# Attention: output with queries on partitions, scaled per group, and 32-row products for the new values

## The chip, the cores and the metric

One core of a Trainium2 chip. The metric is the device time of one execution, in microseconds.

## What is computed

The whole program is an attention layer and three low-rank layers, each added to its input. The change is in the attention, for 64 sequences of 32 tokens with 8 key heads, 4 query heads to each, and 512 cached keys in 16 pages:

```python
scores = jnp.einsum('bqhd,bkhd->bhqk', q, k_all) * SCALE       # k_all: 512 cached keys, then 32 new ones
scores = jnp.where(valid[:, None, None, :], scores, -1e+30)
probs = jax.nn.softmax(scores, axis=-1)
o = jnp.einsum('bhqk,bkhd->bqhd', probs, v_all)
return jnp.einsum('bse,de->bsd', o.reshape(bsz, seqlen, HQ * D), Wo)
```

Everything is float32; the scores are three products of high and low parts in a shorter format (fp32r).

## The kernel before

Three stages run one after another: `project` (queries, keys, values, to memory), `attend`, and `finish` (output weights and the low-rank layers). `attend` is the one that changes.

Its unit of work is one key head of one sequence: the 32 tokens of its 4 query heads are 128 rows. There are 512 units; 4 units in a row (`HALF_HEADS`) are a group, 8 a sequence. Every engine runs the same loop over 16 units, each step written out by hand, with its own lags, so that at step n TensorE scores unit n, turns the probabilities of unit n-2 and weighs the values of unit n-3. The engines meet only through counting semaphores.

For each unit:
- SyncE has fetched the 16 pages of keys, the queries and the new keys into `kqraw`, two buffers by sequence; the next fetch into a buffer waits until the unit 8 back is split (`kq_lo_ready`). GpSimd gathers the value rows into `v`, also two buffers.
- ScalarE makes the high part (`split_high`, L723), VectorE the low part (`split_low`, L785), in a ring of four.
- `score` on TensorE (L842 to L844) writes two banks of PSUM; there are two such pairs, used in turn, so it waits for the mask of the unit two back.
- VectorE adds the mask and takes the maximum (`mask_scores`, L795), ScalarE takes exponentials and their sum (L732).
- VectorE inverts the sum (`invert_sum`, L804) and scales the 512 cached probabilities (L809) and the 32 new ones (L814), which it puts beside those of the other heads of the group.
- `turn_probs` (L858) turns four 128x128 tiles into a bank, ScalarE copies them to `probsT` (L739), and `weigh` (L882) multiplies: values stationary, probabilities moving, so that the output has the head dimension on partitions. The four heads of a group fill one bank; the two groups of a sequence have a bank each.
- Once per group the new probabilities of four heads are turned together (L865), copied (L745), and multiplied by the new values (`weigh_new`, L896). The new values of head h lie in rows 32h to 32h+31 of a 128-row tile that is zero elsewhere (filled once, L773), so each product has 128 rows. Two of the four products are in one step, two in the next.
- ScalarE copies the finished bank to `oT` (`group_out`, L753) and SyncE stores it (L631).

`ps` has 8 banks: 0 to 3 scores, 4 and 5 turned probabilities, 6 and 7 outputs.

## Time and profile before

| | us |
|---|---|
| median of 3 runs | 2473.03 (2472.97 to 2474.24) |
| profiled execution | 2477.89 |
| its span, first to last instruction | 2476.1 |
| attention, first to last score | 661.9 to 1867.1 |

| engine | busy us | share |
|---|---|---|
| PE (TensorE) | 2316.9 | 94% |
| PEld (its weight loads) | 2068.2 | 84% |
| DVE (VectorE) | 1751.5 | 71% |
| ACT (ScalarE) | 1646.7 | 67% |
| POOL (GpSimd) | 832.6 | 34% |

The span in 40 equal slices of 62 us, in tenths busy; attention is slices 11 to 30:

```profile
PE   8998888887399899999999999999996999999998
DVE  4277777777499799999999999999995322222222
ACT  4466667676299799999999999999995322222221
PEclk9999999999599999999999999999998999999999
```

Shares are averages over stages with different limits, so the attention has to be read by itself. A TensorE record is longer than the distance to the next record, as products are pipelined; the distance between starts is what a product costs. A float32 product is two records of the same line, one in the fp32r format or a turn is one. VectorE's and ScalarE's records overlap a little in the same way.

### The profile page before, as it was taken

To read this page: it belongs to the slowest core of one execution; us is meant where nothing else is said; L and a number is where in the kernel's file an instruction comes from. 1 tells how busy PE (TensorE), PEld (TensorE's weight loads), DVE (VectorE), ACT (ScalarE), POOL (GpSimd) and SP (SyncE) were. 2 spreads that over 40 slices of the span, in tenths; PEclk is the share of its full clock that TensorE was granted. 3 is DMA by queue.
4 is the path that set the end of the run, shared out by engine and by line. 5 is a ranking of instruction groups with operands and counts; after the bars stand their busy time and mean duration, and the time that the engine had idled before them with its cause. 6 is when DMAs were issued, how large, how long until landed. Compare 5 with 4: busy or idle time off the path is not lost. (4 is left out here: it accounts for less than half of the span.)

```text
span 2476.1 us, 53986 instructions
## 1 busy us (share of the span) xinstructions
PE 2316.9 (94%) x15264; PEld 2068.2 (84%) x15264; DVE 1751.5 (71%) x3873; ACT 1646.7 (67%) x4618; POOL 832.6 (34%) x824
## 2 busy tenths in 40 slices
PE   8998888887399899999999999999996999999998
PEld 7876666765299899999999999999995777777776
DVE  4277777777499799999999999999995322222222
ACT  4466667676299799999999999999995322222221
POOL 0022222222233233333333333333323344444543
PEclk9999999999599999999999999999998999999999
DMA  5233333333699888888888888898876433332331
GB/s 192 89 96 103 111 102 96 100 100 95 221 316 352 275 284 296 302 287 294 301 295 286 301 300 284 296 305 282 298 272 198 130 96 99 94 102 90 103 96 60
DMA packets 422285, 495.31 MB, mean 200 GB/s; under 512 B 39571, under 2 KB 342723, under 8 KB 419654
## 3 DMA queue, kind: packets, MB, share of 16 engines
q1 hardware_dynamic: 376454, 347.21, 42.5%
q0 software_dynamic: 45760, 147.31, 18.0%
q8 instruction: 25, 0.41, 0.1%
q14 instruction: 46, 0.38, 0.0%
HBM read 290.94 MB, written 88.08 MB: 153 GB/s over the span
## 5 line engine op out<-in xcount | busy, mean ns | idle before, releaser
L882 PE MATMUL banks<-a_probsT,a_v 128*128 128x128 f32 x4096 | 542.9, 276 | 6.7 <-ACT a_probsT L739 6.7
L882 PEld LDWEIGHTS banks<-a_probsT,a_v 128*128 128x128 f32 x4096 | 499.7, 192 | 6.9 <-issue 6.9
L785 DVE TENSOR_TENSOR a_kqlo<-a_kqraw,a_kqhi 128x672 fp32r<-128x672 f32 x512 | 437.3, 854 | 33.6 <-ACT a_kqhi L723 33.6
L705 POOL DMA_INDIRECT a_v<-in_v_rows,a_vrow_now x256 | 259.3, 1013 | 599.3 <-PE banks L896 537.1
L795 DVE CUSTOM_DVE_ANT_0 a_scores<-banks,a_mask 128x544 f32<-128x544 f32 x512 | 369.3, 721 | 72.9 <-PE banks L844 55.1
L723 ACT CAST a_kqhi<-a_kqraw 128x672 fp32r<-128x672 f32 x512 | 381.4, 745 | 34.7 <-DMA a_kqraw<-in_k_cacheT 26.5
L842 PE MATMUL banks<-a_kqhi 128*128 128x272 f32 x1024 | 339.9, 332 | 56.4 <-DVE a_kqlo L785 56.4
L732 ACT ACTIVATE a_probs<-a_scores,a_nmax 128x544 f32<-128x544 f32 x512 | 387.5, 757 | 5.3 <-DVE a_nmax L795 2.9
L739 ACT COPY a_probsT<-banks 128x512 f32<-128x512 f32 x512 | 301.7, 589 | 112.8 <-PE banks L858 112.4
L481 PE MATMUL banks<-p_wh,p_xh 128*128 128x512 f32 x768 | 306.7, 399 | 63.7 <-DVE p_by_sin L411 56.0
L858 PE MATMUL banks<-a_ident,a_probs 128*128 128x128 f32 x2048 | 308.3, 273 | 0.0
L481 PE MATMUL banks<-p_wh,p_xl 128*128 128x512 f32 x768 | 300.6, 391 | 0.0
L481 PE MATMUL banks<-p_wl,p_xh 128*128 128x512 f32 x768 | 300.0, 391 | 0.0
L1094 POOL DMA_INDIRECT f_down<-in_down,f_down_now x192 | 216.5, 1127 | 247.3 <-PE banks L1275 197.2
L844 PE MATMUL banks<-a_kqhi,a_kqlo 128*128 128x272 f32 x1024 | 298.5, 292 | 0.0
L246 POOL TENSOR_TENSOR p_rinv<-p_mean_sq,p_minus_half 128x8 f32<-128x8 f32 x80 | 137.4, 1718 | 475.7 <-DVE p_rotated L420 366.8
L843 PE MATMUL banks<-a_kqlo,a_kqhi 128*128 128x272 f32 x1024 | 295.4, 288 | 0.0
L298 ACT ACTIVATE banks<-banks,p_rinv 128x128 f32<-128x128 f32 x640 | 172.1, 358 | 150.6 <-POOL p_rinv L246 150.6
L809 DVE TENSOR_SCALAR a_probs<-a_probs,a_rsum 128x512 f32<-128x512 f32 x512 | 254.1, 496 | 0.0
L1233 PE MATMUL banks<-f_woh,f_oh 128*128 128x512 f32 x512 | 227.0, 443 | 23.7 <-DVE f_wol L1201 21.5
L858 PEld LDWEIGHTS banks<-a_ident,a_probs 128*128 128x128 f32 x2048 | 244.3, 140 | 0.1
L842 PEld LDWEIGHTS banks<-a_kqhi 128*128 128x128 f32 x1024 | 195.7, 191 | 57.3 <-issue 56.4
(119 smaller groups left out, 4250.0 us busy)
## 6 DMA issues: line engine op xcount, KB each, us to landing
a_kqraw<-a_kcache SPq DMA_DIRECT2D x880, 128.0 KB
q_scratch<-p_xstage SPq DMA_DIRECT2D x128, 256.0 KB, 2.8
a_kqraw<-q_scratch SPq DMA_DIRECT2D x64, 512.0 KB
o_scratch<-a_oT SPq DMA_DIRECT2D x128, 256.0 KB, 5.8
f_o_raw<-o_scratch SPq DMA_DIRECT2D x128, 256.0 KB, 2.9
a_kqraw<-in_k_cacheT SPq DMA_DIRECT2D x144, 128.0 KB
p_wraw<-in_w_all SPq DMA_DIRECT2D x12, 1024.0 KB, 5.5
v_scratch<-p_vout SPq DMA_DIRECT2D x32, 256.0 KB, 2.0
```

What stands on the lines that cost most here:

```text
L481: last = pe.matmul(ps[:, n % BANKS, :], x_part[:, t // X_TILES, kt, cols], w_part[:, c, kt, :], start=(kt == 0 and x_part is xh and w_part ...
L705: pool.indirect_dma_start(v[:, par, j, :], None, a["v_rows"], bass.IndirectOffsetOnAxis(ap=vrow_now[:, par, j:j + 1], axis=0))\
L723: act.copy(kqhi[:, n % RING, :].rearrange("d (j s) -> d j s", s=PSIZE), kqraw[:, par, :, n % HK, :])\
L732: act.activation(probs[:, n % SLOTS, :], scores[:, par, :], ACT.Exp, bias=nmax[:, par:par + 1], scale=-1.0, accum_out=sums[:, n % 4:n % 4 ...
L739: act.copy(probsT[:, par, :, :].rearrange("k j q -> k (j q)"), ps[:, turn_bank(n), :])\
L785: dve.tensor_tensor(kqlo[:, n % RING, :].rearrange("d (j s) -> d j s", s=PSIZE), kqraw[:, par, :, n % HK, :], kqhi[:, n % RING, :].bitcast ...
L795: dve.tensor_tensor_reduce(scores[:, par, :].rearrange("q (a k) -> q a k", a=2), ps[:, 2 * par:2 * par + 2, 0:HALF_KEYS], mask[:, (n // HK ...
L842: pe.matmul(out, kqhi[:, slot, q_cols], kqhi[:, slot, keys], start=True, stop=False)
L843: pe.matmul(out, kqhi[:, slot, q_cols], kqlo[:, slot, keys], start=False, stop=False)
L844: last = pe.matmul(out, kqlo[:, slot, q_cols], kqhi[:, slot, keys], start=False, stop=True)
L858: last = pe.transpose(ps[:, turn_bank(n), P * j:P * j + P], probs[:, n % SLOTS, P * j:P * j + P], ident[:, :])
L882: last = pe.matmul(ps[:, OUT_BANK + half, P * place:P * place + P], v[:, b_par, j, D * (n % HK):D * (n % HK) + D], probsT[:, par, j, :], s ...
```

## The change

- `weigh` swaps its operands: probabilities stationary, values moving. The output has the 128 query rows on partitions. Each head of a group has a bank of its own, banks 4 to 7, and both groups of a sequence use these four.
- Probabilities are no longer scaled. VectorE gathers the new probabilities of a group in one copy and inverts four sums in one operation (`gather_new`), multiplies the four output banks by the inverses into `o_out` (`normalize`, 7 steps after the unit), and turns the result in blocks of 32x32 into `oT` (`turn_out`, 2 steps later). `group_out` on ScalarE goes.
- The new values are in `v_new`, 32 rows to a head, with no zeros. `weigh_new` is four products of 32 rows each, head h on rows 32h to 32h+31 and into bank 4+h, all in one step.
- Scores have one pair of banks (0 and 1) instead of two; turned probabilities use banks 2 and 3. `score` now waits for the mask of the unit before. The turn of the new probabilities moves to the start of the next step, into bank 3, behind ScalarE's copy out of that bank.
- The output weights are laid out in memory in the order that the 32x32 turn gives.

```diff
-        SLOTS = 4
+        SLOTS = 2 * HALF_HEADS
-        OUT_BANK = 6
-        def turn_bank(n, new=False):
-            return 4 + (n + n // HALF_HEADS + new) % 2
+        OUT_BANK = 4
+        OUT_LAG = 7
+        out_banks = ps[:, OUT_BANK:OUT_BANK + HALF_HEADS, 0:D]
+        def turn_bank(n):
+            return 2 + n % 2
+        NEW_BANK = turn_bank(HALF_HEADS - 1)
...
-        v = sb("v", [P, 2, KEY_TILES, HK * D])
+        v = sb("v", [P, 2, GATHERS, HK * D])
+        v_new = sb("v_new", [P, 2, HALVES, D])
...
+                    sp.dma_start(v_new[rows, par, :, :], src[h]).then_inc(v_new_loaded[par], 16)
...
-            sp.wait_ge(zeroed, 1)
...
-                wait(act, new_scaled, u - SLOTS + 1)
-                wait(act, rsum_ready, u - 3)
+                if n % HALF_HEADS == 0:
+                    wait(act, new_gathered, group - 1)
+                    wait(act, rsum_ready, group - 1)
...
+                if (n - 6) % HALF_HEADS == HALF_HEADS - 1 and there(i, n - 6):
+                    new_turned_out(i, n - 6)
                 if there(i, n - 5):
                     turned_out(i, n - 5)
...
-                                         ps[:, 2 * par:2 * par + 2, 0:HALF_KEYS],
+                                         ps[:, 0:2, 0:HALF_KEYS],
...
+            def gather_new(i, n):
+                dve.wait_ge(probs_ready, u + 1)
+                wait(dve, new_turned, group - 1)
+                dve.tensor_copy(probs_new[:, g_par, :, :], probs[:, first:first + HALF_HEADS, CACHED:KEYS])\
+                   .then_inc(new_gathered, 1)
+                wait(dve, normalized, group - 1)
+                dve.reciprocal(rsum[:, g_par, :], sums[:, first:first + HALF_HEADS]).then_inc(rsum_ready, 1)
+            def normalize(i, n):
+                dve.wait_ge(group_done, group + 1)
+                dve.wait_ge(rsum_ready, group + 1)
+                wait(dve, oT_ready, group)
+                dve.tensor_tensor(o_out[:, :, :], out_banks,
+                                  rsum[:, g_par, :].unsqueeze(2).to_broadcast([P, HALF_HEADS, D]), ALU.mult)\
+                   .then_inc(normalized, 1)
+            def turn_out(i, n):
+                dve.wait_ge(normalized, group + 1)
+                wait(dve, o_stored[half], 16 * (2 * i + n // HK))
+                dve.transpose(oT[:, half, :], o_out[:, :, :].rearrange("q h d -> q (h d)")).then_inc(oT_ready, 1)
             def step(i, n):
+                if last_of_group(n - OUT_LAG) and there(i, n - OUT_LAG):
+                    normalize(i, n - OUT_LAG)
+                if last_of_group(n - OUT_LAG - 2) and there(i, n - OUT_LAG - 2):
+                    turn_out(i, n - OUT_LAG - 2)
                 if there(i, n - 3):
                     mask_scores(i, n - 3)
                 if there(i, n - 1):
                     split_low(i, n - 1)
+                if last_of_group(n - 4) and there(i, n - 4):
+                    gather_new(i, n - 4)
...
-                wait(pe, scores_masked, u - 1)
+                wait(pe, scores_masked, u)
-                    out = ps[:, 2 * par + part, 0:HALF_KEYS]
+                    out = ps[:, part, 0:HALF_KEYS]
...
+                pe.wait_ge(probs_ready, u + 1)
+                wait(pe, probsT_ready, u - 1)
+                if turn_bank(n) == NEW_BANK:
+                    wait(pe, probsT_new_ready, (PAIR // HALF_HEADS) * i + n // HALF_HEADS)
...
+            def turn_new(i, n):
+                pe.wait_ge(new_gathered, group + 1)
+                wait(pe, probsT_ready, u + 1)
+                pe.transpose(ps[:, NEW_BANK, 0:P], probs_new[:, (n // HALF_HEADS) % 2, :, :]
+                             .rearrange("q h s -> q (h s)"), ident[:, :]).then_inc(new_turned, 1)
-                    wait(pe, oT_ready, group - 1)
+                    wait(pe, normalized, group)
...
+                    last = pe.matmul(out_banks[:, place, :], probsT[:, par, j, :],
+                                     v[:, b_par, j, D * (n % HK):D * (n % HK) + D], start=(j == 0), stop=False)
...
+                for h in range(HALF_HEADS):
+                    rows = slice(SEQ * h, SEQ * h + SEQ)
+                    last = pe.matmul(out_banks[:, h, :], probsT_new[rows, half, :], v_new[rows, b_par, half, :],
+                                     start=False, stop=True)
+                last.then_inc(group_done, 1)
             def step(i, n):
+                place = (n - 3) % HALF_HEADS
+                if place == HALF_HEADS - 1 and there(i, n - 3):
+                    turn_new(i, n - 3)
                 if there(i, n):
                     score(i, n)
                 if there(i, n - 2):
                     turn_probs(i, n - 2)
                 if there(i, n - 3):
                     weigh(i, n - 3)
+                if place == HALF_HEADS - 1 and there(i, n - 3):
+                    weigh_new(i, n - 3)
...
-        "woT": L0_cond_Wo.T.reshape(HQ, D, HID).transpose(1, 0, 2),
+        "woT": L0_cond_Wo.T.reshape(HK, REP, DB, DV, HID).transpose(1, 3, 0, 2, 4).reshape(P, HQ, HID),
```

## Rows read from the trace of the kernel before

**Rows 1.** Window of attention (busy per engine, clock, DMA share, GB/s); its waits.

```profile
1400.00:1800.00 400.00, 400.00 (x3467) 400.00 (x3465) 374.60 (x1026) 362.42 (x771) 140.81 (x148) 1.00 0.87 297
...
PE banks L882 <- ACT a_probsT L739: 6.7, 1, 6.7
```

**Rows 2.** TensorE's timeline in attention: start us, duration us, line, operation, count.

```profile
1202.53 0.37 PE L842 MATMUL banks<-a_kqhi 128*128 128x272 f32 x1
...
1204.70 0.61 PE L896 MATMUL banks<-a_probsT_new,a_v 128*128 128x128 f32 x4
1205.06 0.37 PE L842 MATMUL banks<-a_kqhi 128*128 128x272 f32 x1
...
1206.34 1.06 PE L882 MATMUL banks<-a_probsT,a_v 128*128 128x128 f32 x8
1207.15 0.37 PE L842 MATMUL banks<-a_kqhi 128*128 128x272 f32 x1
...
1209.35 0.37 PE L842 MATMUL banks<-a_kqhi 128*128 128x272 f32 x1
...
1211.88 0.37 PE L842 MATMUL banks<-a_kqhi 128*128 128x272 f32 x1
```

**Rows 3.** Groups by line: count | busy us, mean ns | idle before, releaser.

```profile
L785 DVE TENSOR_TENSOR a_kqlo<-a_kqraw,a_kqhi 128x672 fp32r<-128x672 f32 x512 | 437.3, 854 | 33.6 <-ACT a_kqhi L723 33.6
...
L795 DVE CUSTOM_DVE_ANT_0 a_scores<-banks,a_mask 128x544 f32<-128x544 f32 x512 | 369.3, 721 | 72.9 <-PE banks L844 55.1 <-issue 0.2
...
L809 DVE TENSOR_SCALAR a_probs<-a_probs,a_rsum 128x512 f32<-128x512 f32 x512 | 254.1, 496 | 0.0
...
L814 DVE TENSOR_SCALAR a_probs_new<-a_probs,a_rsum 128x32 f32<-128x32 f32 x512 | 148.4, 290 | 0.0
...
L804 DVE RECIPROCAL a_rsum<-a_sums 128x1 f32<-128x1 f32 x512 | 79.6, 156 | 8.2 <-ACT a_probs L732 1.1
L753 ACT COPY a_oT<-banks 128x512 f32<-128x512 f32 x128 | 73.0, 570 | 2.1 <-PE banks L896 2.1
```

**Rows 4.** Timeline of one unit near the end of attention.

```profile
1857.26 0.37 PE L842 MATMUL banks<-a_kqhi 128*128 128x272 f32 x1
...
1858.48 0.72 DVE L795 CUSTOM_DVE_ANT_0 a_scores<-banks,a_mask 128x544 f32<-128x544 f32 x1 [0.18 <-PE banks L844]
...
1858.73 0.59 ACT L739 COPY a_probsT<-banks 128x512 f32<-128x512 f32 x1 [0.30 <-PE banks L858]
1859.13 0.08 DVE L795 DVE_READ_ACCUMULATOR2_ANT a_nmax<- 128x1 f32 x1
```

**Rows 5.** Timeline, last stage: 128x64 products between full-width ones.

```profile
2002.87 0.39 PE L1233 MATMUL banks<-f_wol,f_oh 128*128 128x512 f32 x1
...
2003.19 1.09 PE L1260 MATMUL banks<-f_xT,f_downT 128*64 128x128 f32 x8
...
2004.20 0.50 PE L1269 MATMUL banks<-f_bwh,f_xTh 128*128 128x512 f32 x1
...
2004.54 0.40 PE L1269 MATMUL banks<-f_bwh,f_xTl 128*128 128x512 f32 x1
...
2004.78 0.39 PE L1269 MATMUL banks<-f_bwl,f_xTh 128*128 128x512 f32 x1
```

**Rows 6.** Groups by line: nearest relatives of the added operations.

```profile
L429 DVE STREAM_TRANSPOSE p_xstage<-p_rotated 128x1024 f32<-128x1024 f32 x80 | 98.8, 1235 | 0.0
...
L1194 DVE TENSOR_TENSOR f_x_now<-f_x_now,banks 128x512 f32<-128x512 f32 x48 | 33.0, 688 | 161.9 <-PE banks L1275 161.9
```

**Rows 7.** SyncE's timeline; its waits (us in total, times, longest).

```profile
1472.49 0.35 SPq L606 DMA_DIRECT2D a_kqraw<-q_scratch  x1
...
1509.90 0.35 SPq L606 DMA_DIRECT2D a_kqraw<-q_scratch  x1
...
SPq L606 <- DVE a_kqlo L785: 39.8, 32, 1.8
...
SPq L656 <- DVE a_v L773: 1.9, 1, 1.9
```

More of the change, by code:

```diff
@@ L570, in attend @@
         rsum_ready = sem("rsum_ready")
[L571 to L572 removed]
+        new_gathered = sem("new_gathered")
+        normalized = sem("normalized")
         oT_ready = sem("oT_ready")
@@ L759, in step @@
                     exponentials(i, n - 3)
-                if there(i, n - 8) and (n - 8) % HALF_HEADS == HALF_HEADS - 1:
-                    group_out(i, n - 8)
                 if there(i, n):
@@ L799, in mask_scores @@
                    .then_inc(scores_masked, 1)
-            def invert_sum(i, n):
-                u = PAIR * i + n
+            def gather_new(i, n):
+                u, first = PAIR * i + n, (n - HALF_HEADS + 1) % SLOTS
+                group, g_par = (PAIR // HALF_HEADS) * i + n // HALF_HEADS, (n // HALF_HEADS) % 2
                 dve.wait_ge(probs_ready, u + 1)
-                dve.reciprocal(rsum[:, n % 4:n % 4 + 1], sums[:, n % 4:n % 4 + 1]).then_inc(rsum_ready, 1)
-            def scale(i, n):
-                u = PAIR * i + n
-                dve.wait_ge(rsum_ready, u + 1)
-                dve.tensor_scalar(probs[:, n % SLOTS, 0:CACHED], probs[:, n % SLOTS, 0:CACHED],
-                                  rsum[:, n % 4:n % 4 + 1], None, ALU.mult).then_inc(probs_scaled, 1)
-                group, place = (PAIR // HALF_HEADS) * i + n // HALF_HEADS, n % HALF_HEADS
-                if place == 0:
-                    wait(dve, new_turned, group - 1)
-                dve.tensor_scalar(probs_new[:, (n // HALF_HEADS) % 2, place, :], probs[:, n % SLOTS, CACHED:KEYS],
-                                  rsum[:, n % 4:n % 4 + 1], None, ALU.mult).then_inc(new_scaled, 1)
+                wait(dve, new_turned, group - 1)
[3 more added lines that the diff above has]
+                dve.reciprocal(rsum[:, g_par, :], sums[:, first:first + HALF_HEADS]).then_inc(rsum_ready, 1)
@@ L847, in turn_probs @@
             def turn_probs(i, n):
-                u, par = PAIR * i + n, n % 2
-                pe.wait_ge(probs_scaled, u + 1)
-                group, place = (PAIR // HALF_HEADS) * i + n // HALF_HEADS, n % HALF_HEADS
-                if place == 1:
-                    wait(pe, probsT_new_ready, group)
-                else:
-                    wait(pe, probsT_ready, u if place == 0 else u - 1)
+                u = PAIR * i + n
+                pe.wait_ge(probs_ready, u + 1)
+                wait(pe, probsT_ready, u - 1)
+                if turn_bank(n) == NEW_BANK:
+                    wait(pe, probsT_new_ready, (PAIR // HALF_HEADS) * i + n // HALF_HEADS)
                 for j in range(GATHERS):
@@ L881, in weigh, with weigh_new @@
                         pe.wait_ge(v_loaded[b_par][j], 16 * (i + 1))
-                    last = pe.matmul(ps[:, OUT_BANK + half, P * place:P * place + P],
-                                     v[:, b_par, j, D * (n % HK):D * (n % HK) + D], probsT[:, par, j, :],
-                                     start=(place == 0 and j == 0), stop=False)
+                    last = pe.matmul(out_banks[:, place, :], probsT[:, par, j, :],
+                                     v[:, b_par, j, D * (n % HK):D * (n % HK) + D], start=(j == 0), stop=False)
                 last.then_inc(pv_done, 1)
-            def weigh_new(i, n, heads):
+            def weigh_new(i, n):
                 group, half = (PAIR // HALF_HEADS) * i + n // HALF_HEADS, (n // HALF_HEADS) % HALVES
@@ L891, in weigh_new @@
                 pe.wait_ge(probsT_new_ready, group + 1)
-                if half == 0 and 0 in heads:
+                if half == 0:
                     pe.wait_ge(v_new_loaded[b_par], 16 * HALF_HEADS * (i + 1))
-                for h in heads:
-                    cols = slice(HALF * half + D * h, HALF * half + D * h + D)
-                    last = pe.matmul(ps[:, OUT_BANK + half, P * h:P * h + P], v[:, b_par, GATHERS, cols],
-                                     probsT_new[:, half, :], start=False, stop=(h == HALF_HEADS - 1))
-                if HALF_HEADS - 1 in heads:
-                    last.then_inc(group_done, 1)
+                for h in range(HALF_HEADS):
[3 more added lines that the diff above has]
+                last.then_inc(group_done, 1)
             def step(i, n):
+                place = (n - 3) % HALF_HEADS
+                if place == HALF_HEADS - 1 and there(i, n - 3):
+                    turn_new(i, n - 3)
                 if there(i, n):
@@ L907, in step @@
                     weigh(i, n - 3)
-                if (n - 3) % HALF_HEADS == HALF_HEADS - 1 and there(i, n - 3):
-                    weigh_new(i, n - 3, range(HALF_HEADS // 2))
-                if (n - 4) % HALF_HEADS == HALF_HEADS - 1 and there(i, n - 4):
-                    weigh_new(i, n - 4, range(HALF_HEADS // 2, HALF_HEADS))
-            over_units(pe, step, 4)
+                if place == HALF_HEADS - 1 and there(i, n - 3):
+                    weigh_new(i, n - 3)
+            over_units(pe, step, 3)
 def finish(nc, ps, a, scratch, out):
```

60 lines of the change are left out of this document (22 added, 38 removed).

## The prediction

> **What bounds the kernel now.** I read the stage table first, for where the time is; then the waits of the attention stage, for who is late; then TensorE's timeline, for the price of each step; last VectorE's, ScalarE's and SyncE's timelines, for how close each is to taking over. In the middle of attention TensorE is busy 400.00 of 400 us at full granted clock, VectorE 374.60, ScalarE 362.42 [rows 1]. In the whole stage TensorE waited once, 6.7 us, for a copy of ScalarE [rows 1]. So here only what TensorE issues counts, until something makes it wait.
>
> A group is four heads ("units"), and there are 128 groups. From score to score the timeline gives 2.53, 2.09, 2.20 and 2.53 us: 9.35 us a group [rows 2]. 2.09 is a plain unit (score, turn_probs, weigh). 2.20 has the turn of the new probabilities, 0.11. 2.53 has half of the products with the new values, 0.44 for four records, and there are two such halves, 0.88 a group. Without the new products a group costs TensorE 9.35 - 0.88 = 8.47 us, and in the new kernel it issues the same six score products, four turns and four value products per unit, and one extra turn per group. Swapping which operand of a value product is stationary leaves both at 128x128, so I cost it at nothing. What TensorE gains or loses is therefore in the new products and in new waits.
>
> **The new products.** Today each is a 128-row product against rows that are mostly zero, two records each. After the change there are still four products and eight records per group, but each uses 32 rows of the array and its own bank. No row of the trace shows a 32-row product. Bounds for the eight records: one after another, 8 x 0.11 = 0.88 (rows 2: 0.44 for four); all four products side by side, the two records of one product, 0.22. I take a value between, 0.55: each product is two records on the same 32 rows, so they must follow one another, and the first record of the next product can only run beside the second of the last one, if records start in program order. That is 5 record times, 5 x 0.11.
>
> The price of the change of shape has a near relative: the 128x64 products of the last stage, set between full-width ones [rows 5]. The one before starts at 2002.87 and the first narrow one 0.32 later, where full ones follow each other in 0.24 (2004.54 to 2004.78): 0.08 more. Eight narrow records take 1.01 (2003.19 to 2004.20) against 0.88 for eight full ones; and the second full one comes 0.34 after the first, 0.10 more. Together 0.31; 0.08 of it, the slow first spacing behind two-record products, is paid in attention today already and is in doubt, so 0.23 to 0.31. I take 0.28. The bounds for 32 rows are 0 and 0.6 (twice the row), and 0.28 is nearest the only row. The new products then cost 0.55 + 0.28 = 0.83 in place of 0.88.
>
> Here the Trainium skill speaks against the change too: its page "TensorEngine Tiling (Array Packing)", section Tiling Modes, says that changing the tiling mode drains TensorE, and the trace agrees for 128x64 with the 0.31 above. The same section says that tiles load and multiply in parallel; taken alone that would be the 0.22 of the full overlap. The page "TensorE: Matmul & The Clock Gate", section Part 3 (Packing small matmuls), says that matmuls start and end in program order, which no row here shows; by it the 5 record times would hold.
>
> **VectorE.** Removed per unit: the scaling of the 512 old probabilities (0.496), of the 32 new ones (0.290), and a reciprocal (0.156) [rows 3]. Kept: mask 0.72 and split_low 0.85 [rows 3]. Records overlap a little: the operation behind a mask starts 0.65 after it [rows 4], so I use 0.65 and 0.77. Added per group: the copy of 128x128 new probabilities (between 0.15 and 0.35; the 128x32 operation records 0.29; taken 0.24 net), a reciprocal of 128x4 (0.07 net to 0.16), normalize, 128x512 out of the banks, like the 128x512 sum with a bank at 0.688, and the turn of 128x512, half of the 128x1024 turn at 1.235, so 0.62 to 0.70 [rows 6]. Total per group 4 x 1.42 + 1.6 = 7.3 of 9.4 us: it has room on average. ScalarE loses the 0.570 copy out per group [rows 3] and gains nothing.
>
> The room isn't free everywhere, as the change also takes a buffer away: score(n) may start only when mask(n-1) has finished; before, mask(n-2). Timetable of a unit from its score's start: the mask starts 1.22 later (1857.26 to 1858.48) and its last record ends at about 1.95 (1859.13 + 0.08) [rows 4]. With 0.05 to reach TensorE this is 2.00, against a plain unit of 2.09. So cover of 0.09 hides the added wait if VectorE is free when the score ends. Behind that waiting score TensorE holds its turns and value products, and behind those ScalarE's copies.
>
> When is VectorE not free? Between two masks it has 2.09. Mask, split_low, gather_new and turn_out fall between the same two masks once per group: 0.65 + 0.77 + 0.24 + 0.07 + 0.62 = 2.35, so that mask is 0.26 late and released at 2.26. The score that waits for it stands behind the turn of the new probabilities (0.11), so it was to start at 2.20: a stall of 0.06. Normalize falls between two others: 0.65 + 0.77 + 0.62 = 2.04, no stall if the group's products are done in time, and they are, as they end with the step before. The next value product waits for normalize: it starts 1.28 after its score (1205.06 to 1206.34 [rows 2]), and normalize, from about 0.15 on, ends by 0.85. No stall. The turn of the new probabilities now goes first in its step and waits for ScalarE's copy out of the same bank, which starts 1.47 after the score and takes 0.59 [rows 4]: 2.06 + 0.05 against 2.09, 0.02 of stall. I take 0.08 a group for all stalls; bounds 0 and 0.3 (the 0.26, the 0.02 and no cover).
>
> **SyncE and the loads.** The v_new loads and stores are as many as before. The store of a half waits for turn_out, a step or two later than the old copy, but behind it in the queue stands a load that waits for split_low anyway; cost nothing, and up to 1 us per batch if that cover is gone. The queue matters as a floor: two batches take 37.41 us (1472.49 to 1509.90), and SyncE waited for split_low in 32 of them, 39.8 us, 1.24 us each time [rows 7]. Without this wait its own issuing takes 37.41 - 1.24 = 36.17 us for two batches, 9.04 a group. TensorE can't get below that by much, however cheap the products become.
>
> **The rest.** The zero fill at the start of attention goes. SyncE waited 1.9 us for it [rows 7]; it waits there for its own first load as well, issued in the same moment, so the gain lies between 0 and 1.9 us, once. I take 0, as the load is the likelier last. At the end the last group is normalised and turned (0.69 + 0.65) where a copy of 0.57 stood: +0.8 us, once. The weights' order changes on the host alone.
>
> **Sum.** 8.47 + 0.83 + 0.08 = 9.38 us a group against 9.35: +0.03 x 128 = +4 us, +0.8 at the end, so +5 us. On the profiled execution (2477.9 us, span 2476.1) that is 2482.7; the runs' median is 2473.0, 4.9 lower, so I forecast 2478 us. With the overlap and the switch at plausible ends (0.1 a group either way, 13 us) this case covers 2465 to 2491.
>
> **Rivals.**
> - *Full overlap.* All four products run side by side, or the switch costs next to nothing: new products 0.22 + 0.28 = 0.50, or 0.55 + 0. Group 9.05 to 9.10, -0.25 to -0.30 x 128 = -32 to -38 us, +1: 2436 to 2442, and SyncE's floor of 9.04 stops it there. For it: four banks, four sets of rows. Against it: the order of the records.
> - *No overlap, but the drain.* 0.88 + 0.28 = 1.16; +0.36 x 128 = +46, +1: 2520. If the 32-row products are run as full ones without a switch, the change doesn't do what it says there: 0.88, group 9.43, 2484. For it: no row here shows two products at once. It is slower as soon as the eight records and the switch cost more than 0.80.
> - *VectorE's mask in TensorE's way.* The single score buffer leaves 0.09. If the mask is released 0.19 later than I reckon in each unit (a latency, or an operation of VectorE that takes 0.1 more), TensorE waits 0.1 per unit: +0.4 x 128 = +51, 2525. For it: VectorE is busy 94% today and waits for products, so its masks start late in a part of the units. Against it: it loses 0.9 us a unit and gains 0.4.
>
> **Chances.** Forecast 0.44, full overlap 0.21, no overlap 0.20, mask in the way 0.15. The forecast's own range of 2465 to 2491 lies on both sides of no change: 0.13 faster, 0.13 same, 0.18 slower. Faster by over 0.2% (below 2468): 0.21 + 0.13 = 0.34. Within 0.2%, what a measurement of this kernel can tell: 0.13, with a little of the second rival's mild form 0.15. Slower: 0.51. For 8 in 10 the range takes in both ends: 2438 to 2522.
>
> **What the new profile would show.** The products with new values labelled as 32-row ones, and the time from their first record to the next score: 0.83 here, 0.5 or 1.16 in the rivals. Plain units at 2.09: more, with idle time of TensorE put down to the mask, is the third rival. Once per group a gap of about 0.06 in front of a score, after a mask behind turn_out. SyncE's wait for split_low unchanged at about 1.2 us; near 0 if the first rival holds. Wrong is the forecast most easily by the two numbers that no row holds: how far 32-row products overlap, and what the switch to them costs. Each 0.1 us there is 13 us.

## The result, and the profile after

| | us |
|---|---|
| before, median of 10 runs | 2474.49 (2472.97 to 2476.40) |
| after, median of 10 runs | 2479.05 (2477.36 to 2482.03) |
| ratio after to before, 95% interval | 1.0021 (1.0011 to 1.0031) |
| after, profiled span | 2478.3 (before 2476.1) |
| first to last score, before and after | 1205.2 and 1211.5 |

The kernel became slower by 4.6 us, about 0.2%. Forecast were 2478 us, 5 more than before. The total came out as summed; three of the terms behind it did not, and the experiments below take them one by one. One execution of a later experiment took 2613.77 us at a granted clock of 0.839, where the others had 0.98, and is left out of its figures.

The page of the kernel after: busy times, and slices of 62 us (engines and TensorE's clock in tenths):

```profile
PE 2321.4 (94%) x15264; PEld 2022.6 (82%) x15264; DVE 1579.9 (64%) x2848; ACT 1625.3 (66%) x4490; POOL 894.4 (36%) x824
...
PE   8998888886399999999999999999996999999998
...
DVE  4277777777377677777777777777775322222222
ACT  4466667676388788888888888888885322222221
...
PEclk9999999999699999999999999999998999999999
```

VectorE lost 172 us of work, and its slices in attention fell from 9 to 7. TensorE's stayed full at full clock. The stretch of [rows 1], and VectorE's wait for the scores in attention (us in total, times, longest):

```profile
1400.00:1800.00 400.00, 400.00 (x3449) 383.78 (x3446) 315.73 (x683) 353.69 (x725) 160.84 (x148) 1.00 0.88 294
```

```profile
DVE a_scores L789 <- PE banks L856: 223.3, 340, 2.3
```

TensorE still reads as busy for 400.00 of 400 us. But those spans are modelled, and a wait shorter than the overlap of two records hides in them: 3449 records stand where 3467 stood [rows 1]. What a step costs shows only in the distance between the starts of two scores. TensorE's timeline of one group (start us, duration us, line, operation, count; only the first record of each score is shown):

```profile
1204.76 0.36 PE L854 MATMUL banks<-a_kqhi 128*128 128x272 f32 x1
...
1206.03 1.06 PE L888 MATMUL banks<-a_v,a_probsT 128*128 128x128 f32 x8
1206.86 0.36 PE L854 MATMUL banks<-a_kqhi 128*128 128x272 f32 x1
...
1209.06 0.30 PE L875 MATMUL banks<-a_ident,a_probs_new 128*128 128x128 f32 x1
1209.28 0.37 PE L854 MATMUL banks<-a_kqhi 128*128 128x272 f32 x1
...
1210.55 1.06 PE L888 MATMUL banks<-a_v,a_probsT 128*128 128x128 f32 x8
1211.54 0.50 PE L901 MATMUL banks<-a_v_new,a_probsT_new 32*128 32x128 f32 x8
1211.97 0.40 PE L854 MATMUL banks<-a_kqhi 128*128 128x272 f32 x1
...
1214.11 0.36 PE L854 MATMUL banks<-a_kqhi 128*128 128x272 f32 x1
```

The steps are 2.10, 2.42, 2.69 and 2.14 us. Over the 17 groups from 1000 to 1160 us the means are: step with the turn of the new probabilities 2.44, step with the new products 2.68, the two plain ones 2.14 each; 9.40 us a group, where the kernel before had 9.35 [rows 2]. 0.05 x 128 groups is 6.4 us, and the attention took 6.3 more (table above). The rest of the difference in span, 2476.1 to 2478.3, lies outside: the first score starts at 658.9 where it started at 661.9, and after the last score there are 607.9 us where there were 609.0.

VectorE and ScalarE beside that group:

```profile
1205.98 0.72 DVE L789 CUSTOM_DVE_ANT_0 a_scores<-banks,a_mask 128x544 f32<-128x544 f32 x1 [0.60 <-PE banks L856]
...
1206.63 0.08 DVE L789 DVE_READ_ACCUMULATOR2_ANT a_nmax<- 128x1 f32 x1
1206.63 0.85 DVE L779 TENSOR_TENSOR a_kqlo<-a_kqraw,a_kqhi 128x672 fp32r<-128x672 f32 x1
...
1207.40 0.22 DVE L801 COPY a_probs_new<-a_probs 128x128 f32<-128x128 f32 x1
...
1207.54 0.17 DVE L805 RECIPROCAL a_rsum<-a_sums 128x4 f32<-128x4 f32 x1
1207.63 0.68 DVE L822 STREAM_TRANSPOSE a_oT<-a_o_out 128x512 f32<-128x512 f32 x1
...
1208.23 0.69 DVE L789 CUSTOM_DVE_ANT_0 a_scores<-banks,a_mask 128x544 f32<-128x544 f32 x1
1208.33 0.59 ACT L741 COPY a_probsT<-banks 128x512 f32<-128x512 f32 x1
```

Against the terms of the sum, these rows say:

| term, us a group | predicted | in the trace after |
|---|---|---|
| plain work of four units and one turn | 8.47 | 8.47 (3 x 2.09 + 2.20, taken over from the kernel before) |
| new products with their switch | 0.83 | 0.59 (2.68 - 2.09) |
| turn of the new probabilities waits | 0.02 | 0.24 (2.44 - 2.20) |
| mask late, over the plain steps | 0.06 | 0.10 (2 x 2.14 - 2 x 2.09) |
| sum | 9.38 | 9.40 |

What was saved in the products was lost in front of the turn. The plain step also has its reason in these rows: the mask starts 1.22 after its score as before, its last record ends at 1206.71, and the next score starts at 1206.86, 0.15 later, where the prediction allowed 0.05. So the chain from score to mask to score is 2.10 long, and ends even a step in which nothing is late. Once in a sequence the mask starts 1.31 after its score instead of 1.22, and that plain step takes 2.18; the run with the score's wait listed last shows the reason. The step behind the new products takes 2.13.

### The profile page after: what moved, and what is told of

Same layout as the page of the kernel before. It is cut to its first block and busy times, and to the rows that moved or that the text cites. A ratio compares the mean times of both kernels' runs of the same rounds, so it can differ in the third digit from the quotient of the medians.

```text
span 2478.3 us, 52672 instructions
## 1 busy us (share of the span) xinstructions
PE 2321.4 (94%) x15264; PEld 2022.6 (82%) x15264; DVE 1579.9 (64%) x2848; ACT 1625.3 (66%) x4490; POOL 894.4 (36%) x824
## 5 line engine op out<-in xcount | busy, mean ns | idle before, releaser
L888 PE MATMUL banks<-a_v,a_probsT 128*128 128x128 f32 x4096 | 541.9, 275 | 0.0
L888 PEld LDWEIGHTS banks<-a_v,a_probsT 128*128 128x128 f32 x4096 | 498.5, 192 | 0.0
L705 POOL DMA_INDIRECT a_v<-in_v_rows,a_vrow_now x256 | 271.2, 1059 | 411.3 <-PE banks L901 349.4
L699 POOL TENSOR_SCALAR a_mask<-a_key_pos,a_seqlen_now 128x544 f32<-128x544 f32 x64 | 161.7, 2527 | 323.0 <-DVE a_nmax L789 322.5
```

Source lines behind the costliest of these rows:

```text
L888: last = pe.matmul(out_banks[:, place, :], probsT[:, par, j, :], v[:, b_par, j, D * (n % HK):D * (n % HK) + D], start=(j == 0), stop=False)
```

## Experiments

The theory is called A throughout: the group's time is the four terms above, the products overlap fully and pay a switch, and the single score buffer makes the chain of the mask the length of a plain step. Times are medians; the ratio is to the kernel before, run on the same chip.

**The turn of the new probabilities, moved behind the score.** Theory A says that it waits for ScalarE's copy and holds the score up.

```diff
-                if place == HALF_HEADS - 1 and there(i, n - 3):
-                    turn_new(i, n - 3)
                 if there(i, n):
                     score(i, n)
+                if place == HALF_HEADS - 1 and there(i, n - 3):
+                    turn_new(i, n - 3)
```

> The changed kernel with one call moved: the turn of the new probabilities stands behind the score of its step, not in front of it. Theory A (the new waits gave back what the 32-row products won): the turn no longer waits for ScalarE's copy, and the step that held it, 2.44 us, falls to about 2.2, where the late mask then ends it; the turn's 0.11 goes to the next step. Group 9.41 to 9.29, about -15 us against the changed kernel, so 2464. Theory B (the turn costs 0.33 wherever it stands): the next step grows by what this one loses, no change, 2479.

Measured 2465.93 us, ratio 0.9970 (0.9958 to 0.9981): 13 us less than the changed kernel, and less than the kernel before. TensorE's timeline:

```profile
1211.09 0.36 PE L854 MATMUL banks<-a_kqhi 128*128 128x272 f32 x1
...
1213.30 0.36 PE L854 MATMUL banks<-a_kqhi 128*128 128x272 f32 x1
...
1214.13 0.27 PE L875 MATMUL banks<-a_ident,a_probs_new 128*128 128x128 f32 x1
...
1216.10 0.39 PE L854 MATMUL banks<-a_kqhi 128*128 128x272 f32 x1
```

The turn now costs its bare 0.11 to 0.12 (step 2.80 for 2.68). The step that had it fell only from 2.42 to 2.21, not to 2.09: behind the turn stood the late mask, the one in front of which VectorE turns the output. In the mean over the attention 2.44 fell to 2.22 and 2.68 rose to 2.80, so the group fell from 9.40 to 9.29: 0.11 x 128 is 14 us, for 13 measured. So the term that was put at 0.02 cost ten times that, and half of it hid another wait.

**The new products on all 128 rows.** The four products stay, and only the row slices go. Outputs with the other heads' new values in them are the consequence.

```diff
-                    rows = slice(SEQ * h, SEQ * h + SEQ)
-                    last = pe.matmul(out_banks[:, h, :], probsT_new[rows, half, :], v_new[rows, b_par, half, :],
+                    last = pe.matmul(out_banks[:, h, :], probsT_new[:, half, :], v_new[:, b_par, half, :],
```

> The changed kernel, but each product with the new values takes all 128 rows of the tile instead of its own 32 (the values of the four heads are then mixed, which leaves their separation out). Eight full-width records per group and no change of shape. Theory A: the eight 32-row records with the way in and out cost about 0.62 us a group, full ones 0.88 to 0.90: +0.26 to 0.28 a group, +33 to +36 us, 2512 to 2515. Rival (as predicted, 0.83 with drain): +0.05 to 0.07, +6 to +9 us, 2485 to 2488.

Measured 2513.41 us, ratio 1.0153 (1.0132 to 1.0175), 34 us above the changed kernel.

```profile
1207.50 0.37 PE L854 MATMUL banks<-a_kqhi 128*128 128x272 f32 x1
...
1209.65 1.06 PE L900 MATMUL banks<-a_v_new,a_probsT_new 128*128 128x128 f32 x8
1210.47 0.37 PE L854 MATMUL banks<-a_kqhi 128*128 128x272 f32 x1
```

The step is 2.97, so full products cost 2.97 - 2.09 = 0.88, the figure of the kernel before. Four 32-row products save 0.29 in their step. They give 0.03 of it back in the step behind, which takes 2.11 here and 2.13 in the changed kernel: the first record of a score behind 32-row products stands 0.23 before the second, where it is 0.20 elsewhere. So the saving is 0.26 a group (9.66 - 9.40), 33 us. Without it the change as a whole would have cost 39 us: the rest of it (one score buffer, the waiting turn) is slower by 0.31 a group (9.66 - 9.35).

**The 32-row products done twice.** This splits the 0.59 into the products and the switch, as the second four pay no switch. The new values count twice in the output.

```diff
-                for h in range(HALF_HEADS):
-                    rows = slice(SEQ * h, SEQ * h + SEQ)
-                    last = pe.matmul(..., start=False, stop=True)
+                for again in range(2):
+                    for h in range(HALF_HEADS):
+                        rows = slice(SEQ * h, SEQ * h + SEQ)
+                        last = pe.matmul(..., start=False, stop=(again == 1))
```

> The changed kernel with the four 32-row products of a group issued twice in a row, eight more records inside the same stretch (the new values count double). It gives the price of four such products without the change of shape. Fully side by side: two to three record times, 0.22 to 0.33 us a group, +28 to +42 us. Overlapped by pairs only, as the prediction took it: 0.55, +70 us. One after another: 0.88, +113 us.

Measured 2508.61 us, ratio 1.0146 (1.0129 to 1.0163): 29.6 us above the changed kernel, 0.23 a group.

```profile
1214.38 0.73 PE L902 MATMUL banks<-a_v_new,a_probsT_new 32*128 32x128 f32 x16
1215.04 0.40 PE L854 MATMUL banks<-a_kqhi 128*128 128x272 f32 x1
```

Sixteen records take 0.66 to the next score where eight took 0.43. Eight records, four products, cost 0.23, two record times of 0.11 and no more: the four heads run fully side by side. The starts of the single records, which the line above merges, show it in the changed kernel itself: four start 0.007 apart from 1211.537 to 1211.557, and the other four from 1211.751 to 1211.771, where full-width records start 0.11 apart. The one set of four in the changed kernel costs 0.59 in its step, so 0.36 is left for the change of shape, besides the 0.03 in the step behind. The rows place it: the first narrow record comes 0.99 behind the start of the value products, where a score comes 0.81 behind it [rows 2], and the score behind it 0.20 later than the 0.23 account for. The Trainium skill, page "TensorEngine Tiling (Array Packing)", section Tiling Modes, says that different tiles work in parallel and that changing the mode drains the engine. The trace agrees on both: 0.23 where full ones take 0.88, and 0.36 for the way there and back.

**The kernel before, made to wait for the mask of the unit before.** One part of the change alone: four score banks remain, but the wait is the changed kernel's.

```diff
-                wait(pe, scores_masked, u - 1)
+                wait(pe, scores_masked, u)
```

> The kernel before with one wait made stricter: score(n) waits for the mask of unit n-1, as if there were one pair of score banks; the banks stay as they are. It gives the price of the given-up score buffer alone, with the old load on VectorE. If a mask reaches TensorE about 2.10 us after its score began, plain units of 2.09 grow by 0.01 to 0.05 and those whose mask VectorE starts late by up to 0.3: +5 to +60 us. If the chain was as short as predicted (2.00): +0 to +30 us.

Measured 2483.53 us, ratio 1.0041 (1.0027 to 1.0055): +10 us, of which the steps of its trace account for 8 (9.41 a group for 9.35). Its steps without new products are 2.09 to 2.25, 2.17 in the mean, against 2.09 and 2.20 before. One chain of its rows:

```profile
1205.09 0.37 PE L842 MATMUL banks<-a_kqhi 128*128 128x272 f32 x1
...
1206.44 0.72 DVE L795 CUSTOM_DVE_ANT_0 a_scores<-banks,a_mask 128x544 f32<-128x544 f32 x1
1207.09 0.08 DVE L795 DVE_READ_ACCUMULATOR2_ANT a_nmax<- 128x1 f32 x1
...
1207.62 0.37 PE L842 MATMUL banks<-a_kqhi 128*128 128x272 f32 x1
```

Here the mask starts 1.35 after its score as VectorE is still busy, and yet its step of 2.53 covers it, because half of the new products stand in it. The third rival's mechanism is real in the shorter steps, at a fifth of its price of 51 us.

**Turn of the output one step later, alone.** This takes away the late mask of the step with turn_out without touching the turn of the new probabilities.

```diff
-                if last_of_group(n - OUT_LAG - 2) and there(i, n - OUT_LAG - 2):
-                    turn_out(i, n - OUT_LAG - 2)
+                if last_of_group(n - OUT_LAG - 3) and there(i, n - OUT_LAG - 3):
+                    turn_out(i, n - OUT_LAG - 3)
```

> The changed kernel with turn_out on VectorE one step later, so that it no longer stands before the same mask as gather_new. Theory A: the step of 2.44 us is ended by the turn of the new probabilities waiting for ScalarE, not by the late mask, so nothing changes: 2479 (within 3 us). Theory B, the prediction's (the late mask costs 0.06 a group there): -8 us, 2471.

Measured 2479.75 us, ratio 1.0025 (1.0015 to 1.0034): no difference from the changed kernel. The late mask was not what ended that step; the waiting turn was.

**Both edits together.**

> Both moves together: the turn of the new probabilities behind the score, and turn_out one step later. Theory A: with the turn out of the way the late mask is what ends that step (2.21 us there with the first move alone), so now the second move counts: 2.21 falls to 2.10 to 2.13, and the late mask falls into the long step, which covers it. Group 9.30 to 9.20, -13 us against the first move alone: 2453. If the late mask was not the limit: 2466.

Measured 2460.15 us, ratio 0.9938 (0.9922 to 0.9953): 5.8 us below the first edit alone, where the second edit alone gave nothing. The two waits lay one behind the other, and the turn's hid the late mask. Its steps are 2.80, 2.13, 2.10 or 2.18, and 2.10 (2.26 in every fourth group), 9.22 a group. The expected 2453 was missed by 7 us. The group fell by 0.07 instead of 0.10, which is 4 us of it: those 2.26, and the plain steps that the chain still ends. The rest lies outside the steady groups and was not taken apart.

**The score's wait placed last in VectorE's list.** Of the three waits in front of the mask, the score's is the one that is fulfilled last, so it was placed last in the list, on top of both edits.

```diff
-                wait_all(dve, dve_passed, (qk_done, u + 1), (mask_ready, 2 * i + n // HK + 1),
-                         (probs_ready, u - 1))
+                wait_all(dve, dve_passed, (mask_ready, 2 * i + n // HK + 1), (probs_ready, u - 1),
+                         (qk_done, u + 1))
```

> Both moves, and the three waits in front of VectorE's mask reordered: the wait for the score comes last, the two that are long fulfilled come first. Theory A: plain units are ended by the chain score, mask, next score (2.10 to 2.18 us against 2.09 of work), and part of it is VectorE stepping through waits after the score is done. About 0.05 to 0.1 comes off the chain; plain units fall to 2.09: group 9.20 to 9.12, -10 us against both moves, 2443. SyncE's floor of 9.04 is not yet reached. If the chain is not the limit or the order of waits is free: 2453.

Measured 2470.64 us, ratio 0.9984 (0.9975 to 0.9993): 10 us slower than without it, the opposite of what was expected. Two steps of the run with both edits, then one of this run (the score's last record, and the mask):

```profile
1205.74 0.29 PE L856 MATMUL banks<-a_kqhi,a_kqlo 128*128 128x272 f32 x1
1206.26 0.72 DVE L789 CUSTOM_DVE_ANT_0 a_scores<-banks,a_mask 128x544 f32<-128x544 f32 x1 [0.42 <-PE banks L856]
...
1207.84 0.29 PE L856 MATMUL banks<-a_kqhi,a_kqlo 128*128 128x272 f32 x1
1208.44 0.72 DVE L789 CUSTOM_DVE_ANT_0 a_scores<-banks,a_mask 128x544 f32<-128x544 f32 x1 [0.69 <-PE banks L856]
```

```profile
1206.73 0.29 PE L856 MATMUL banks<-a_kqhi,a_kqlo 128*128 128x272 f32 x1
1207.31 0.72 DVE L789 CUSTOM_DVE_ANT_0 a_scores<-banks,a_mask 128x544 f32<-128x544 f32 x1
```

The mask starts 0.58 after the start of the score's last record, where it was 0.52 in most steps and 0.60 in one step of eight. The plain steps of 2.10 went to 2.17 and those behind the new products from 2.13 to 2.20; the one of 2.18 stayed at 2.17. The wrong guess is a clean test of the chain: 0.06 to 0.07 more between score and mask, and every step that the chain ends longer by that.

Why it went the wrong way stands in VectorE's semaphore instructions, which the trace holds and the views above leave out. They don't follow the order of the list. With the score's wait listed first, the wait for `probs_ready` stands ahead as an instruction of its own, and a single instruction, directly in front of the mask, waits for the score and the mask table. With it listed last, the score's wait is the first of two instructions, and the second, with the two waits that are long fulfilled, starts 0.07 behind it. In the step of 0.60 above the same form stands in the kernel without this edit: the score's wait, then one more instruction. So the plain step of 2.18 in the changed kernel is a matter of how the waits were packed, and VectorE was not late there.

**One wait fewer in front of the mask.** The wait for GpSimd's mask is taken once a sequence, ahead of the others, on top of both edits.

```diff
-                wait_all(dve, dve_passed, (qk_done, u + 1), (mask_ready, 2 * i + n // HK + 1),
-                         (probs_ready, u - 1))
+                if n % HK == 0:
+                    wait(dve, mask_ready, 2 * i + n // HK + 1)
+                wait_all(dve, dve_passed, (qk_done, u + 1), (probs_ready, u - 1))
```

> Both moves, and VectorE's mask with one wait fewer between the score and its start: the wait for the mask table stands in one unit of eight only, ahead of the others. Putting the score's wait last had made the chain longer by 0.07 us (mask 0.59 instead of 0.52 behind the last score record) and plain units followed, 2.10 to 2.17. If the chain is what ends plain units, a shorter one must show the other way: mask at 0.46 to 0.49, plain units of 2.13 and 2.14 fall towards the 2.09 of TensorE's own work, group 9.22 to 9.10 or 9.15, -9 to -15 us against both moves: 2445 to 2451. If a fulfilled wait costs nothing: 2460.

Measured 2458.18 us, the median of five from 2452.19 to 2465.76, ratio 0.9928 (0.9915 to 0.9940). The step of 2.18 is 2.08: no semaphore instruction stands between score and mask in it any more, the mask starts 0.47 after the score's last record instead of 0.60, and TensorE's own work ends the step. The other plain step went only from 2.10 to 2.09 (mask at 0.51), and those behind the new products are at 2.12 to 2.25. By the medians of its steps the group is 9.15, for 9.22 with both edits.

The time did not follow: the interval overlaps that of both edits (0.9922 to 0.9953), and the expected 2445 to 2451 was not reached. The profiled execution is the longest of the five. In it ScalarE waited 22.5 us for loads in nine places, for 9.2 in two with both edits, and SyncE 96.7 us for VectorE's turned output (97.9 with both edits), with the next loads queued behind that store.

**The pace of the loads, three tries.** The prediction put SyncE's floor at 9.04 us a group. The first try left out the new products and kept a wait in their place, on top of the run with the score's wait listed last:

```diff
-                for h in range(HALF_HEADS):
-                    rows = slice(SEQ * h, SEQ * h + SEQ)
-                    last = pe.matmul(..., start=False, stop=True)
-                last.then_inc(group_done, 1)
+                pe.wait_ge(pv_done, PAIR * i + n + 1)
+                pe.sem_inc(group_done, 1)
```

> The previous kernel with the four products with the new values left out (their share of the output is missing). TensorE's own work is then 8.47 us a group and some 0.2 for a wait that stands in for the products' signal: 8.7. If SyncE's issuing is the floor as predicted, 9.04 a group, ScalarE waits for the loads once a sequence and the group takes 9.04: 2479 - 0.37 x 128 = 2431. If there is no floor, 8.7: 2479 - 0.7 x 128 = 2389.

Measured 2477.14 us, ratio 1.0013 (1.0003 to 1.0022). It tells nothing of the floor: the stand-in, a wait of TensorE for its own value products, cost a step of 2.78 (2.94 in every second group), as much as the 2.80 with the products.

The second kept one full product in place of the four, on top of both edits:

```diff
-                for h in range(HALF_HEADS):
-                    rows = slice(SEQ * h, SEQ * h + SEQ)
-                    last = pe.matmul(out_banks[:, h, :], probsT_new[rows, half, :], v_new[rows, b_par, half, :],
-                                     start=False, stop=True)
+                last = pe.matmul(out_banks[:, HALF_HEADS - 1, :], probsT_new[:, half, :], v_new[:, b_par, half, :],
+                                 start=False, stop=True)
```

> Both moves, and of the four 32-row products with the new values only one is left, as a full 128-row product (the other heads' new values are left out, and this one mixes them). No change of shape, two records: 0.22 us a group in place of 0.62. TensorE's group falls from 9.22 to 8.82. If SyncE's issuing is a floor at 9.04 a group: 2460 - 0.18 x 128 = 2437, with SyncE no longer waiting for anything and ScalarE waiting for loads. If there is no floor: 2460 - 0.40 x 128 = 2409.

Measured 2459.75 us, ratio 0.9939 (0.9925 to 0.9953): the step with the product fell from 2.80 to 2.42, and the time did not move. ScalarE waited 64.5 us for loads in 25 places, up to 8.7 at once. By the medians of its steps the group is 8.81, but the mean from 850 to 1800 us is 9.32: late loads take the rest. Both times expected were wrong, and the 9.04 counted from SyncE's issuing was not reached.

Was it the queue, which stood 99.9 us at stores? The last two runs move the store of a sequence's second half from ahead of the next fetch to behind its first quarter (and the last ones to the end), in the two kernels above:

```diff
                 for j in range(NPP):
+                    if j == NPP // 4 and not is_number(b, 0, 1, 2):
+                        store(b - 3, 1)
                     if j == 3 * NPP // 4 and not is_number(b, 0, 1):
                         store(b - 2, 0)
...
-                if not is_number(b, 0):
+                if is_number(b, BATCH - 1):
                     store(b - 1, 1)
```

> The run with one full product of new values in place of the four of 32 rows (its output is therefore not the reference's), with the same move of the second store. TensorE issues 8.8 us a group there and the kernel still took 2460 us, as ScalarE waited 64.5 us for loads. Theory A: the queue stood at the stores; with them out of the way the pace of loads is that of SyncE's own issuing, 9.04 us a group by the trace of the kernel before. Then the time is about 2437 us (2459.75 less the 0.18 to 0.2 us a group between 9.23 and 9.04, with 128 groups), and SyncE waits for neither stores nor buffers for long. Theory B: loads are limited by what the DMA engines move, and the time stays within 5 us of 2460. Theory C: nothing of the queue limits any more and TensorE's 8.8 us a group come through: 2410 us.

Measured 2455.94 us (2452.21 to 2466.97), ratio 0.9918 (0.9902 to 0.9935); the profiled execution is the longest of the four. SyncE's, then ScalarE's wait for loads, in attention:

```profile
SPq L634 <- DVE a_oT L825: 72.8, 25, 9.7
...
ACT a_kqhi L726 <- DMA a_kqraw<-a_kcache: 59.7, 26, 8.9
```

The loads are as late as before, and the time lies within the 5 us of 2460 that theory B gave, 19 us above A's. But the edit took only a part of SyncE's wait at the store away (99.9 to 72.8 us), so it doesn't show what the loads would do with the store wholly out of their way. One late load, in SyncE's timeline, in ScalarE's, and in a table of windows (us, TensorE, its weight loads, VectorE, ScalarE, GpSimd, clock, DMA share, GB/s):

```profile
1481.88 5.02 SPq L619 DMA_DIRECT2D a_kqraw<-a_kcache  x8
1487.19 0.36 SPq L634 DMA_DIRECT2D o_scratch<-a_oT  x1
1487.70 2.51 SPq L619 DMA_DIRECT2D a_kqraw<-a_kcache  x4
```

```profile
1498.22 0.75 ACT L726 CAST a_kqhi<-a_kqraw 128x672 fp32r<-128x672 f32 x1 [5.72 <-DMA a_kqraw<-a_kcache]
```

```profile
1495.00:1500.00 5.00, 0.73 (x3) 0.74 (x4) 0.86 (x1) 1.78 (x4) 0.00 (x0) 0.88 1.05 347
1500.00:1503.00 3.00, 3.00 (x20) 3.00 (x18) 2.05 (x4) 1.69 (x5) 0.41 (x1) 0.63 1.09 375
```

SyncE had issued the last page by 1490.21 and stood at nothing, and the data was there 8 us later, with all DMA engines full (1.05) at 347 GB/s. So this load is late behind the queue, not in it. Whether it is what the engines can move, or that two buffers leave too little time for a fetch of 13 us and a landing of 8, these runs don't separate. Only this one of the 26 places is shown.

> The run with the turn behind the score, turn_out a step later and one wait fewer, and in it SyncE issues the store of the second half of a sequence after a quarter of the pages of the next sequence's fetch, and no longer ahead of that fetch. There SyncE waited 97 us for VectorE's turn_out with the next loads queued behind it, and ScalarE waited 22.5 us for loads, nine times. Theory A: these loads come late because SyncE's queue stands at the store. Then SyncE's wait for oT falls below 30 us, ScalarE's waits for loads go to under 3 us, and the time falls by 5 to 8 us to 2452 to 2455 us. Theory B: the loads are late through the memory side (what GpSimd's gather and SyncE move together), or through the buffers that they fill. Then ScalarE's waits for loads stay near 20 us and the time at 2460.

Measured 2453.72 us (2451.97 to 2456.21), ratio 0.9915 (0.9899 to 0.9932). Waits in attention:

```profile
SPq L634 <- DVE a_oT L826: 41.3, 14, 8.9
```

```profile
ACT a_kqhi L726 <- DMA a_kqraw<-a_kcache: 9.9, 4, 8.1
```

The time is the one that A gave, but so are the shorter ones of the run without the moved store (2452.19 and 2453.14 us), and the intervals overlap, so a gain is not shown. SyncE's wait for the output fell from 96.7 to 41.3 us (below 30 was expected), ScalarE's for loads from 22.5 to 9.9 (under 3 expected). As the profile of the other run is of its longest execution, 2465.76 us, and this one of 2453.88, part of that difference can lie between executions: that late loads come from the queue is likely and not shown. This run has the lowest median of those that compute the whole output: 21 us, 0.85%, below the kernel before and 25 below the changed one. Its mean from 850 to 1800 us is 9.16 a group.

## Why the prediction came out, and where it didn't

- *What bounds the kernel.* Held: only what TensorE issues or waits for counted. VectorE's 172 us and ScalarE's copy brought nothing by themselves.
- *Operand swap at nothing.* Held: a plain step is 2.09 when nothing is late, as in the run with one wait fewer.
- *Eight records of 32 rows: 0.55 taken, 0.23 measured.* The step that failed is the argument that the next product's first record can only run beside the last one's second. The lower bound, all four side by side, was the truth. The rule weighed there, that matmuls start and end in program order, does not imply that a second product waits until the first one's first record is through: the starts 0.007 apart show that it doesn't. The same section of the Trainium skill, Part 3 of the page "TensorE: Matmul & The Clock Gate", says that multiple matmuls run concurrently in the array, and the trace agrees.
- *The switch: 0.28 taken, 0.36 measured.* The nearest row, 128x64 at 0.31 [rows 5], was a fair price, a little low, and inside its bounds of 0 and 0.6. With the records: 0.59 for 0.83, and 0.03 more in the step behind, where the forecast had nothing. That was nearly the first rival, priced at 0.50, and the sign "first new record to next score" read 0.43, below all three values named.
- *The turn of the new probabilities: 0.02 taken, 0.24 measured.* The copy it waits for ends at 1208.92, 2.06 after the score, as predicted. The turn starts at 1209.06, 0.14 later and not 0.05, and the next score another 0.22 later, where the turn was priced at 0.11. After a wait the full spacing of a turn to a score shows, which inside a stream is half hidden. The first experiment took it away.
- *The mask's release: 0.06 taken, 0.10 measured, in another place.* 0.05 was allowed from the mask's end to the next score, and it is 0.15. With it the cover of 0.09 is gone: the plain steps became 2.10 to 2.18. Some 0.03 of the 0.10 belongs to the score behind the 32-row products instead. That is the third rival at a tenth of a microsecond a group instead of 0.4. The step behind turn_out, where the 0.06 was expected, had the longer wait in front of it. Normalize held nothing up, as forecast: with full products its step takes 2.11, the length of the chain.
- *SyncE.* Its wait for split_low was to stay at about 1.2 us. It was 27.6 us in 33 times, 0.84 each, and the wait at the store, now for turn_out, rose from 11.7 to 49.8 us. "Cost nothing" held for the changed kernel. As a floor for faster ones 9.04 a group was not reached: the run with one full product averaged 9.32, held by loads that landed late, which a count of SyncE's own issuing can't show.
- *Start and end.* +0.8 us at the end was not seen: from the last score on the span has 1.1 us less. The first score came 3 us earlier. Neither was taken apart.

So +5 was forecast and +4.6 measured, because a gain of 0.24 that was missed in the products stood against losses of 0.22 and 0.04 that were missed in the waits. That these cancel is luck: each of the first two alone is 28 to 31 us, more than the half-width of 13 us that the forecast gave itself. The first and the third rival's mechanisms were both at work, the overlap in full, the late mask in part.

## What to carry to other kernels

When a buffer is taken away, write down the loop that it closes (score, mask, score) and compare its length with the step; a cover smaller than the 0.15 us that the release itself takes is none. An operation that waits for another engine belongs behind the work that doesn't, as the queue behind it pays not only the wait but the full spacing after it. And where two waits end the same step, removing the one that is hidden shows nothing; remove both before concluding that neither costs. Where a chain over engines ends the step, count the semaphore instructions between the signal and the operation in the trace; the order in the source doesn't give them.

## What was not expected of the hardware

- Four products of 32 rows in four banks, two records each, take 0.23 us, two record times; with full rows 0.88. Their records start 0.007 us apart. The way into and out of that shape costs 0.36 between full-width products, and 0.03 more in the score behind.
- From the end of VectorE's last mask record to TensorE's next product passed 0.15 us, in every run and in each step that the mask ended; from ScalarE's copy 0.14.
- Each semaphore instruction between the score's signal and the mask shows: the mask came 0.47 us after the start of the score's last record with none, 0.51 to 0.52 with one, 0.58 to 0.60 with two.
- GpSimd's building of the mask, unchanged in the code, takes longer in the changed kernel, and its small copy L697 three times as long (580 ns; before 193):

```profile
L699 POOL TENSOR_SCALAR a_mask<-a_key_pos,a_seqlen_now 128x544 f32<-128x544 f32 x64 | 161.7, 2527 | 323.0 <-DVE a_nmax L789 322.5 <-POOL a_seqlen_now L697 0.4
```

  The kernel before has 138.3 us and 2161 ns there. All runs built on the changed kernel have 2525 to 2528 ns, the one built on the kernel before 2164. The cause is open; VectorE's work and the sizes of the buffers both changed.
- After TensorE had stood idle for some 5 us in the run of the windows above, its granted clock was 0.63 over the next 3 us (partly at 1.2 GHz) and 1.00, 2.4 GHz, after that, and the step behind the late one took 3.25 us where it otherwise takes 2.11. So a late load costs somewhat more than its wait.
